# Logits' bias by TensorE, ScalarE's steps in another order, and W_v times W_out made ahead of the attention in a fused graph and attention kernel

### What is the reference?

```python
x = x + gnn(layernorm(x), W0, b0, W1, b1, src, dst, edge_type)       # 2 layers
h = layernorm(x)
fx_mid = (h @ W_fx + b_fx)          # per head: [N, 64]
x_mid = (h @ W_x + b_x)
w = softmax((x_mid @ W_slice + b_slice) / temp)                      # [N, 64] per head
norm = w.sum(over nodes)
token = (fx_mid^T @ w)^T / (norm + 1e-5)                             # [64, 64] per head
q, k, v = token @ W_q, token @ W_k, token @ W_v
attn = softmax(q @ k^T * 64 ** -0.5)
out = (w @ (attn @ v)).reshape(N, 512) @ W_out + b_out
return x + out
```

### What does the change do?

In the last two blocks, a matmul of a row of ones with the bias row begins the logits' sum in PSUM, ahead of the transposes; VectorE then takes the maximum and the difference straight from PSUM, and the addition of the bias is gone there. ScalarE's order goes from root, root, copy, copy to root, copy, root, copy. In the attention, (attn v) W_out becomes attn (token (W_v W_out)): W_v is transposed and multiplied by the four parts of W_out while other steps run, the tokens are multiplied by that product after the logits, and ScalarE copies the results. The products that made v and the out-slices, with VectorE's two copies of them, are gone. The copy of the norm row has its own counter, and the matmuls with W_fx wait for it only where they use it. Left out below are the counters' new numbers; s_ones is a new semaphore.

```diff
@@ -219,7 +219,11 @@
         def stage4(n):
             return mes[:, 1100 + n * inner:1100 + (n + 1) * inner]

-        tok_t0, tok_t1, q_t, k_t, v_sb, attn, attn_t, os_t = (stage4(n) for n in range(8))
+        ones_row = zero_tile[0:1, 0:P]
+        tok_t0, tok_t1, q_t, k_t, attn, attn_t = (stage4(n) for n in range(6))
+        mixed_v = mes[:, 5196:5196 + pairs * dim].rearrange("p (q n) -> p q n", q=pairs)
+        w_vo = mes[:, 6912:6912 + pairs * dim].rearrange("p (q n) -> p q n", q=pairs)
+        w_v_t = mes[:, 7936:7936 + P]
         norm_row = mes[0:1, 6300:6300 + inner]
         tok_rn = mes[:, 6900:6900 + pairs]
         attn_max = mes[:, 6904:6904 + pairs]
...
@@ -969,10 +974,9 @@
                     ffn_block(k)

                 last_pair = ((blocks - 2, side), (blocks - 1, last_main))
-                for k, _ in last_pair:
-                    root(k + blocks)
                 act.wait_ge(s_logits, blocks - 1)
                 for k, buffers in last_pair:
+                    root(k + blocks)
                     copy_transposed(k + 2 * blocks, buffers.x_t_slot, buffers.ps_tr)
                 for k, buffers in last_pair:
                     exponentials(k, buffers)
...
@@ -989,13 +993,25 @@
             act.nop()


+            def copy_pairs(target, source):
+                return nc.scalar.activation(target, source[:, :].rearrange("p (q n) -> p q n", q=2), ACT.Copy)
+
+            act.wait_ge(s_c_pe, E_WV)
+            nc.scalar.activation(w_v_t, ps_tr[:, 0:P], ACT.Copy).then_inc(s_c_act, 1)
+            act.wait_ge(s_c_pe, E_VO0)
+            copy_pairs(w_vo[:, 0:2, :], ps_x).then_inc(s_c_act, 1)
             act.wait_ge(s_c_pe, E_TT)
             nc.scalar.activation(tok_t1, ps_sum[1][:, :], ACT.Copy).then_inc(s_c_act, 1)
+            act.wait_ge(s_c_pe, E_VO1)
+            copy_pairs(w_vo[:, 2:4, :], ps_q[0]).then_inc(s_c_act, 1)
             act.wait_ge(s_c_pe, E_QK)
             nc.scalar.activation(k_t, ps_sum[1][:, :], ACT.Copy).then_inc(s_c_act, 1)
             act.wait_ge(s_c_dve, C_SHIFTED)
             nc.scalar.activation(attn[:, 0:pairs * head], attn[:, 0:pairs * head], ACT.Exp, scale=scale
                                  ).then_inc(s_c_act, 1)
+            act.wait_ge(s_c_pe, E_MIXED_V)
+            copy_pairs(mixed_v[:, 0:2, :], ps_q[1])
+            copy_pairs(mixed_v[:, 2:4, :], ps_q[2]).then_inc(s_c_act, 1)
             act.wait_ge(s_c_pe, E_MIX)
             act.wait_ge(s_stored[0], 16 * stores_all)
             nc.scalar.activation(mix[:, 2:4, :], ps_tr[:, :].rearrange("p (q n) -> p q n", q=2), ACT.Copy
...
@@ -1283,13 +1299,15 @@
                 step(vec.tensor_copy(buffers.xn2[:, dim:dim + 1], at(valid, k, 1)))
                 layer_norm(buffers.x2, buffers.xn2[:, 0:dim], k + blocks, lambda: None)

-            def shift_logits(k, buffers=main):
+            def shift_logits(k, buffers=main, biased=False):

                 dve.wait_ge(s_logits, k + 2)
-                step(vec.tensor_tensor(buffers.logits, buffers.ps_logits[:, :], bias_fold[:, :], ALU.add))
                 by_head = buffers.logits.rearrange("p (h g) -> p h g", h=heads)
-                step(vec.tensor_reduce(buffers.head_max, by_head, AX_X, ALU.max))
-                vec.tensor_tensor(by_head, by_head, buffers.head_max.unsqueeze(2).to_broadcast([P, heads, head]),
+                raw = buffers.ps_logits[:, :].rearrange("p (h g) -> p h g", h=heads) if biased else by_head
+                if not biased:
+                    step(vec.tensor_tensor(buffers.logits, buffers.ps_logits[:, :], bias_fold[:, :], ALU.add))
+                step(vec.tensor_reduce(buffers.head_max, raw, AX_X, ALU.max))
+                vec.tensor_tensor(by_head, raw, buffers.head_max.unsqueeze(2).to_broadcast([P, heads, head]),
                                   ALU.subtract).then_inc(s_shifted, 1)

             def normalise(k, buffers=main):
...
@@ -1376,13 +1394,15 @@

                 with step.loop(iters - 2, COMBINE_STEPS + SOFTMAX_STEPS) as k:
                     ffn_beside_sums(k)
+                vec.memset(ones_row, 1.0).then_inc(s_ones, 1)
                 ffn_beside_sums(iters - 2, last=True)

                 norm_block(blocks - 2, h_block[:, :], side, 0)
                 norm_block(blocks - 1, carry[:, :], last_main, blocks - 2)
-                for act_on in (shift_logits, normalise):
-                    act_on(blocks - 2, side)
-                    act_on(blocks - 1, last_main)
+                shift_logits(blocks - 2, side, biased=True)
+                shift_logits(blocks - 1, last_main, biased=True)
+                normalise(blocks - 2, side)
+                normalise(blocks - 1, last_main)
             with dve.Else():
                 step = Chain(dve, s_dve_g)
                 fold_slices()
...
@@ -1461,7 +1481,8 @@
             step(last)
             done()
             dve.wait_ge(s_c_pe, E_TT)
-            vec.tensor_copy(tok_t0, ps_sum[0][:, :])
+            step(vec.tensor_copy(tok_t0, ps_sum[0][:, :]))
+            done()
             step(vec.tensor_copy(norm_row, ps_tr[0:1, :]))
             done()
             dve.wait_ge(s_c_pe, E_TOK)
...
@@ -1472,8 +1493,6 @@
             dve.wait_ge(s_c_pe, E_QK)
             step(vec.tensor_copy(q_t, ps_sum[0][:, :]))
             done()
-            dve.wait_ge(s_c_pe, E_V)
-            vec.tensor_copy(v_sb, ps_tr[:, :])
             dve.wait_ge(s_c_pe, E_LOGITS)
             attn_q = attn[:, 0:pairs * head].rearrange("p (q n) -> p q n", q=pairs)
             halves = [slice(a * head, (a + 1) * head) for a in range(2)]
...
@@ -1497,9 +1516,6 @@
             dve.wait_ge(s_c_pe, E_ATTN_T)
             step(vec.tensor_copy(attn_t, ps_sum[0][:, :]))
             done()
-            dve.wait_ge(s_c_pe, E_OS)
-            step(vec.tensor_copy(os_t, ps_sum[1][:, :]))
-            done()
             dve.wait_ge(s_c_pe, E_MIX)
             dve.wait_ge(s_stored[0], 16 * stores_all)
             step(vec.tensor_copy(mix[:, 0:2, :], ps_x[:, :].rearrange("p (q n) -> p q n", q=2)))
...
@@ -1676,12 +1692,17 @@
                     pe.wait_ge(s_w_copied, k + 1)
                 transpose_block(buffers.xn2, copied, buffers.ps_tr).then_inc(s_tr, 1)

-            def slice_logits(k, buffers=main, copied=None):
+            def begin_logits(buffers):
+
+                mm(buffers.ps_logits[:, :], ones_row, bias_fold[0:1, :], start=True, stop=False)
+
+            def slice_logits(k, buffers=main, begun=False):
                 pe.wait_ge(s_tr_copied, k + (2 * copies + 1))
-                pe.wait_ge(s_w_copied, (k if copied is None else copied) + 1)
+                if not begun:
+                    pe.wait_ge(s_w_copied, k + 1)
                 for c in range(2):
                     last = mm(buffers.ps_logits[:, :], x_t[:, buffers.x_t_slot, c * P:(c + 1) * P],
-                              w_fold[:, c, :], start=(c == 0), stop=(c == 1))
+                              w_fold[:, c, :], start=(c == 0 and not begun), stop=(c == 1))
                 last.then_inc(s_logits, 1)

             def use_weights(k, buffers=main, last_block=False):
...
@@ -1756,10 +1777,15 @@
                                         fetched=(m, iters + 1 + ahead, ahead % 2, ahead))
                 ffn_beside_sums(iters - 2, last_tiles, carried1 + carried2)

+                pe.wait_ge(s_ones, 1)
+                pe.wait_ge(s_sum_free[0], 2 * iters + 1)
+                begin_logits(side)
+                pe.wait_ge(s_w_copied, blocks - 1)
+                begin_logits(last_main)
                 transpose_norm(blocks - 2, side)
-                slice_logits(blocks - 2, side, blocks - 2)
+                slice_logits(blocks - 2, side, begun=True)
                 transpose_norm(blocks - 1, last_main)
-                slice_logits(blocks - 1, last_main, blocks - 2)
+                slice_logits(blocks - 1, last_main, begun=True)
                 use_weights(blocks - 2, side)
                 use_weights(blocks - 1, last_main, last_block=True)
             with pe.Else():
...
@@ -1793,8 +1819,17 @@
             def part(tile, q):
                 return tile[:, q * P:(q + 1) * P]

+            transpose_into(ps_tr[:, 0:P], diag_w[:, 3, :]).then_inc(s_c_pe, 1)
+            pe.wait_ge(s_c_act, A_WV)
+            pe.wait_ge(s_late, 48)
+            pe.wait_ge(s_w_copied, blocks + 1)
+
+            def join_v_out(target, q):
+                return mm(target[:, (q % 2) * dim:(q % 2 + 1) * dim], w_v_t, w_out_sb[:, q, :], start=True, stop=True)
+
+            join_v_out(ps_x, 0)
+            join_v_out(ps_x, 1).then_inc(s_c_pe, 1)
             pe.wait_ge(s_c_dve, C_TOKENS)
-            pe.wait_ge(s_w_copied, blocks + 1)
             for k in range(2):
                 for q in range(pairs):
                     transpose_into(part(ps_sum[k], q), tokens[:, q, k * P:(k + 1) * P])
...
@@ -1803,36 +1838,37 @@
             last.then_inc(s_c_pe, 1)
             pe.wait_ge(s_c_dve, C_TT)
```

(26 more changed lines are left out.)

### Where does the old version spend its time?

One profiled execution on the slowest core, in us unless ns is written; L12 is line 12 of the kernel. 1 busy time (PEld: TensorE's weight loads), 2 busy tenths in 40 slices (PEclk: granted clock), 3 DMA queues, 4 the chain that ended last, 5 costly groups with the idle time before them and its releaser, 6 DMA issues.

```text
span 4072.2 us, 58075 instructions
## 1 busy us (share of the span) xinstructions
PE 2954.3 (73%) x9559; PEld 1956.4 (48%) x9559; DVE 1403.2 (34%) x2808; ACT 504.7 (12%) x942; POOL 2910.8 (71%) x3093
## 2 busy tenths in 40 slices
PE   8999787777887776667766666666666666666669
PEld 3444555555555444444444444444444444444447
DVE  6887223232232222222233333333333333333332
ACT  3333001010010000000011111111111111111110
POOL 1777777777777777777777777777777777777740
PEclk9999899999999888888888888878888888888889
DMA  6998444656555444444443344343443434434426
GB/s 199 339 349 305 145 135 157 188 187 202 180 176 174 143 130 140 138 131 140 137 119 116 115 117 117 114 116 114 116 116 114 117 114 117 117 114 116 116 83 182
DMA packets 281432, 615.70 MB, mean 151 GB/s; under 512 B 79643, under 2 KB 156165, under 8 KB 268806
## 3 DMA queue, kind: packets, MB, share of 16 engines
q0 software_dynamic: 147072, 401.80, 33.8%
q1 hardware_dynamic: 119042, 200.53, 14.3%
q10 hardware_dynamic: 14980, 10.48, 0.8%
HBM read 467.20 MB, written 145.35 MB: 150 GB/s over the span
## 4 chain that ended last, share of the span: by engine, by line
POOL 48%; issue 22%; PE 14%; DVE 8%; DMA 7%; ACT 0%; POOLq 0%; DVEq 0%; ACTq 0%; SPq 0%
POOL messages L681 48%; PE ps_sum L1646 7%; DMA messages<-table,rows_now 6%; PE ps_q L1550 4%; PE ps_q L1845 2%; DVE onehot L1149 2%; DVE onehot L1144 2%; DMA table<-table_out 1%; DVE h_block L1315 1%; DVE rows_now L1237 1%; DVE stats L1037 0%; DVE xn L1052 0%; PE ps_q L1691 0%; DVE h_block L1321 0%; DVE carry L1323 0%
## 5 line engine op out<-in xcount | busy, mean ns | idle before, releaser
L681 POOL DMA_INDIRECT messages<-table,rows_now x2728 | 2589.4, 949 | 832.2 <-issue 808.1
L1646 PE MATMUL ps_sum<-messages,onehot 128*128 128x256 f32 x5984 | 1791.6, 455 | 948.5 <-DMA messages<-table,rows_now 916.8
L1646 PEld LDWEIGHTS ps_sum<-messages,onehot 128*128 128x128 f32 x5984 | 1292.1, 224 | 1428.3 <-DMA messages<-table,rows_now 1079.0
L1550 PE MATMUL ps_q<-w_rel,x_t 128*128 128x512 f32 x1568 | 694.7, 596 | 3.1 <-ACT x_t L823 3.1
L1315 DVE TENSOR_TENSOR h_block<-ps_sum,carry 128x256 f32<-128x256 f32 x98 | 41.6, 425 | 1250.4 <-PE ps_sum L1646 1190.7
L1550 PEld LDWEIGHTS ps_q<-w_rel,x_t 128*128 128x128 f32 x1568 | 296.4, 192 | 338.7 <-issue 319.6
L1238 DVE TENSOR_TENSOR onehot<-ps_tr,edge_col 128x2048 f32<-128x2048 f32 x196 | 449.0, 2291 | 0.0
L681 POOL DMA_INDIRECT messages<-table,edge_row x264 | 250.6, 949 | 161.2 <-DMA table<-table_out 82.0
L1065 DVE TENSOR_TENSOR table_out<-ps_q,bias 128x512 f32<-128x512 f32 x196 | 135.6, 692 | 385.1 <-PE ps_q L1550 381.3
L1321 DVE TENSOR_TENSOR h_block<-h_block,ps_sum 64x256 f32<-64x256 f32 x98 | 41.6, 425 | 632.6 <-PE ps_sum L1646 632.6
L843 ACT ACTIVATE table_out<-table_out 128x512 f32<-128x512 f32 x196 | 118.4, 626 | 489.3 <-DVE table_out L1065 273.5
(11 more groups left out here) (214 smaller groups left out, 1425.4 us busy)
## 6 DMA issues: line engine op xcount, KB each, us to landing
table<-table_out SPq DMA_DIRECT2D x96, 1024.0 KB, 4.8
carried<-table SPq DMA_DIRECT2D x3968, 1.0 KB
carried<-table ACTq DMA_DIRECT2D x3968, 1.0 KB
messages<-table,rows_now POOLq DMA_INDIRECT x2728
spilled_messages<-messages SPq DMA_DIRECT2D x44, 512.0 KB, 5.9
messages<-spilled_messages SPq DMA_DIRECT2D x176, 128.0 KB, 3.0
w_rel<-slice_weights_t SPq DMA_DIRECT2D x50, 256.0 KB, 3.7
slice_weights_t<-weights_t SPq DMA_DIRECT2D x49, 256.0 KB, 2.5
```

The costliest lines, as they stand in the source:

```text
L681: pool.indirect_dma_start(out=target, out_offset=None, in_=table, in_offset=bass.IndirectOffsetOnAxis(ap=rows, axis=0)).then_inc(semaphore ...
L1550: last = mm(ps_q[c][:, :], x_t[:, slot, k * P:(k + 1) * P], w_rel[:, k, c * bank:(c + 1) * bank], start=(k == 0), stop=(k == 1))
L1646: last = mm(ps_sum[h][:, 0:dim], onehot[:, h, t, :], source, start=(t == 0), stop=(t == tiles[-1]))
```

### How fast was the old version?

| what | before |
|---|---|
| median of 3 runs | 4073.57 us (4072.16 to 4081.15) |
| profiled execution, its own time | 4074.14 us |
| span of the profile | 4072.2 us, 58075 instructions |
| TensorE matmul (PE) busy | 2954.3 us, 73% |
| TensorE weight load (PEld) busy | 1956.4 us, 48% |
| VectorE (DVE) busy | 1403.2 us, 34% |
| ScalarE (ACT) busy | 504.7 us, 12% |
| GpSimd (POOL) busy | 2910.8 us, 71% |
| the output loop's matmuls (L1845), 400 | 86.9 us, 380 ns each |
| mean granted TensorE clock | 0.879 |

### Faster or slower?

Run time stayed within half a per cent, down by 0.2%.

The changed kernel takes 4062.52 us in the median of 13 runs (4059.28 to 4065.82); the kernel before, run beside it, takes 4069.15 us in the median of 13 (4066.09 to 4081.15). The ratio is 0.998, with a 95% interval of 0.9972 to 0.9989, which is a gain of 4.5 to 11.4 us. The medians lie 6.63 us apart.

What follows compares the result with a forecast made beforehand. The change acts only in the last 140 us, a serial chain between engines: 2.3 + 0.67 + 2.92 - 0.5 = 5.4 us of steps, plus 0.9 us of clock, off 4073.57 us give 4067.3 us, range 4063.5 to 4071.2.

Steps and rivals of the forecast that it cites:

- The base: Time of the kernel before, 4073.57 us, from which the forecast gain was taken to reach 4067.3 us.
- The last two blocks, 2.3 us: Last two blocks: copy of transposed rows about 1.6 us earlier, VectorE's bias add of 0.69 us gone; together 2.3 us.
- The norm row, 0.67 us: Attention: the norm row's copy, 0.67 us, no longer stands between the transposed tokens and the next matmuls.
- The out-slice product, 2.92 us: Attention: the out-slice product, its copy and the wait between go, saving 2.92 us.
- The charge of 0.5 us: Attention: 0.5 us charged where new products and their copies don't quite fit into waits of TensorE and ScalarE.
- The clock, 0.9 us: Logits and closing products: new matmuls partly fill TensorE's waits, raising its clock; at most some 3 us, 0.9 taken.
- strongest way to a loss: Output loop: low TensorE clock reaching into it adds fifteen microseconds, about 4083 us; slower by over 0.2%: chance 0.05.
- the less likely side: Whole kernel: faster by over 0.2%, under 4065.4 us, chance 0.28, against 0.67 for within 0.2%.

### Why the gain was forecast well and the time wasn't

The main cause of the measured gain is the shorter tail, the chain from the last addition of a half sum to the output loop's first matmul: 51.85 us before, 46.10 us after, and 45.96 us in a second profile of the changed kernel. These 5.75 and 5.89 us stand beside 6.63 us (13 runs each) and 5.75 us (10 and 19 runs) between the medians of the times. The kernel before has one profile, but kernels with a piece of the change repeat its code. From the last addition to the first token products (the matmuls that add up the tokens), the old code took 18.65 and 18.39 us and the new code 16.31, 16.31 and 17.34 us. From there to the loop, the old attention took 33.20, 33.64 and 33.95 us and the new one 29.79, 28.62 and 30.57 us. Old and new don't overlap in either stretch.

The gathers' part ahead isn't the cause as far as the runs tell. Its end fell anywhere from 3920.4 to 3930.4 us in eight profiles, earliest in a kernel of which only ScalarE's order was changed; the latest is that of the kernel before, whose profiled execution took 5 us over its median. The tail accounts for the measured gain, and an effect of about 1 us ahead of it isn't excluded.

**The base: wrong, and the step that put the time outside its range.** The prediction took its 6.3 us off 4073.57 us, the median of three runs, and allowed 3.8 us below its forecast. In the runs made beside the changed kernels, the kernel before took 4069.15, 4068.41 and 4068.15 us (medians of 13, 27 and 19). So the base was 4.4 to 5.4 us high, about as much as the whole gain. The three runs, 4072.16 to 4081.15 us, are among the 13, and the other ten have a median of 4068.80 us; of all 59 runs only 13 took 4072.16 us or more. Why the three lay so high no run shows. The same 6.3 us off 4069.15 us make 4062.9 us; 4062.52 us were measured. The range should have held the doubt on the base as well.

**The size of the gain: near, in part by luck.** The forecast's 6.3 us were 5.4 us of steps and 0.9 us of clock. The first profile gives 5.75 us: 2.34 us in the last two blocks, 0.40 us at the norm row, 2.92 us for the out-slice product and 0.09 us in the closing stage. Two misses nearly cancelled, the clock's gain that mostly didn't come and a charge of 0.5 us that wasn't needed, and the interval of 4.5 to 11.4 us is too wide to tell 5.75 from 6.3 us.

**The last two blocks, 2.3 us: right in the first profile (18.65 to 16.31 us), by other steps than written, and 1.31 us in the second (17.34 us).** The steps forecast were the copy of the transposed rows ahead of the second root, and the bias's addition. The copy did move 1.58 us closer to the transposes, and 0.73 us went with the addition. Not foreseen was that ScalarE's table load starts 0.37 us later: the transposes came 5.98 us after the last addition and not 5.62 us. With the changed kernel, but ScalarE's wait for the earlier blocks' logits put behind the first root, it was 5.62 us again. The logits ran partly at the higher clock (3.52 us in place of 3.78 us, and 1.98 in place of 2.10 us for the second block), which made up for it; in the second profile they took 3.78 and 2.45 us and didn't. With ScalarE's new order and nothing else this stretch gained 1.05 us.

**The norm row, 0.67 us: too much.** The prediction took its copy out of the chain whole. The first matmul with W_fx came 0.58 us sooner (2.95 to 2.37 us after the tokens' transposes began), but the bias row's matmul then waited 0.30 us for the copy, and the stage grew from 5.30 to 5.48 us. Net 0.40 us.

**The out-slice product, 2.92 us: right.** From the attention's transposes to the first matmul of the last product (with W_out before, with the joined product after) it took 4.42 us before and 1.50 us after; in the second profile of the changed kernel it took 1.63 us.

**The charge of 0.5 us for new matmuls that don't fit into waits: not needed.** With the first two products of W_v and W_out ahead of them, the tokens' transposes still waited 0.40 us for VectorE's tokens; with the other two, the products with W_q still waited 0.35 us.

**The clock, 0.9 us: mostly not there.** The prediction expected the new matmuls to fill TensorE's waits well enough to bring part of the tail to the high level. The closing products took 2.07 and 1.53 us in place of 2.08 and 1.62 us, at a granted clock of 0.66 for the stage (0.65 before). TensorE was still idle for 1.94 us before the transposes of the last two blocks and 2.23 us before those of the attention (3.49 and 3.96 us before), and the low level stayed. When matmuls whose results nobody uses were put into these waits of the changed kernel, the first block's logits took 1.98 us, the closing products 1.13 and 1.03 us, the tail 43.81 us and the kernel 4058.86 us (6 runs) against 4068.41 us. So filled waits do bring the high level; the change just doesn't fill them. That an idle array falls to half its clock is what the Trainium skill states in "TensorE: Matmul & The Clock Gate", "What's actually happening"; the traces agree, with 0.50 to 0.54 in the logits.

**The prediction's strongest way to a loss, the low clock reaching into the output loop: it happened, at a seventh of the price.** In the second profile of the changed kernel the closing stage stood at 0.50 throughout (4.62 us in place of 4.23 us), the loop's first 10 us ran at 0.78, and the loop took 91.11 us in place of 89.01 us; the prediction had written 15 us, with no row behind it. The same happened in five of the eight profiles, kernels with a piece of the change among them, and in the two profiles of one kernel it differs, so it is no part of the change that can be told from these runs. What remains open is how often each kernel meets it. With it, the tail's gains of the last two blocks alone and of the attention alone (1.90 and 2.89 us) needn't add up to the whole (5.75 us), and the times of these two kernels (4067.32 and 4065.54 us against 4068.41 us) don't settle them.

The measured ratio of 0.998 lies on the line of 0.2% that the prediction had called the less likely side; the two medians alone lie 0.16% apart.

### What carries over to other kernels?

In a serial tail of small steps, count the steps that leave the chain: here they came to 5.89 us ahead of charges and hopes, and the tail lost 5.75 us. Take the base from more than three runs, as theirs was off by about as much as the whole gain. Where the tail's matmuls run at the low clock, look at TensorE's waits first: matmuls without use, placed in the waits of the changed kernel, took another 2.3 us off its tail (46.10 to 43.81 us). And when the order of an engine's steps is changed, check what its table loads wait for.

### What did the runs show of the hardware that was not expected?

A table load takes part in waiting. Before, the load ahead of the square roots started 0.01 us behind the copy of the weights; with one more wait standing ahead of the root it was the load that waited 0.39 us for the variance, and its 1.28 us came after that. With that wait behind the root, it started at once again (3925.16 us, after a copy that ended at 3925.14 us). "ScalarE: Activation LUTs", "What ACT_TABLE_LOAD costs", in the Trainium skill has about 1283 ns for the load; the traces agree with 1.28 us.

The low stretch of the clock doesn't stay in place from one execution to the next: with the same kernel the first block's logits took 3.52 and 3.78 us, the second block's 1.98 and 2.45 us, and the token products behind them 2.73 and 2.00 us. The tail as a whole differed by 0.14 us, as what one half lost (1.03 us) the other gave back (1.17 us). The Trainium skill, "TensorE: Matmul & The Clock Gate", "What's actually happening", says that the count of slow matmuls of one kernel varies from run to run; these two profiles agree.
